# Rotary embedding in a fused FFN-attention-FFN kernel: the half swap moved from matmul to DMA for chunks 1 to 4

## The edit

For the 64 keys of chunks 1 to 4 the two 32-row halves of each head are now swapped by four DMAs on SyncE's queue, from `raw` into new buffers `rr`, two of them. VectorE multiplies `rr` by the sine in place and then adds; this happens two slots after the projection where it was one. The 16 keys of chunk 0 keep the matmul swap, but their product goes to `rr` too. Projections of chunks 1 to 4 begin one slot later, layer norm tiles 4 to 7 stand two slots later, and statistics of tiles 4 to 7 are taken two slots ahead of the transposition where it was three or four. At the attention's start the weight loads wait for the second tile load where it was the third, the mask is loaded ahead of the second halves of wk and wq, and `wo` is loaded in slot 12 where it was slot 4. Five of the seven expert-weight chunks that were loaded after the barrier are loaded in slot `MAIN0 + NP + 2`, and the conversion of the expert weights begins four slots later.

```diff
 W1_EARLY = [(0, 0), (0, 1), (0, 2), (0, 3), (0, 6), (0, 7), (1, 0), (1, 1), (1, 2)]
-W1_LATE = [(h, k) for h in range(2) for k in range(KC) if (h, k) not in W1_EARLY]
+W1_PAIRS = [(1, k) for k in range(3, KC)]
+W1_LATE = [(0, 4), (0, 5)]
 GROUPS = [(0, 4), (4, 4), (8, 4), (12, 4), (16, 2)]
...
-_u = MAIN0 + 4
+_u = MAIN0 + 5
 for _x in sorted([("k", c, d) for c in range(1, 5) for d in range(8)]
...
     while any(y[0] == "wo" for y in DENSE.get(_u, [])) or len(DENSE.get(_u, [])) >= (
-            2 if _u < MAIN0 + 10 else 1):
+            2 if _u < MAIN0 + 11 else 1):
         _u += 1
...
+def by_dma(key):
...
+    return key[0] in "kq" and key[1] > 0
...
 ROPE = {}
...
         if _x[0] in "kq":
-            ROPE.setdefault(_u + 1, []).append(_x)
+            ROPE.setdefault(_u + (2 if by_dma(_x) else 1), []).append(_x)
 R_ORD = {}
...
-LN_AT = [-1, 1, 3, 5, 12, 13, 14, 15] + [MAIN0 + s for s in (8, 13, 18, 23, 30, 37, 45, 53, 66, 76)]
+LN_AT = [-1, 1, 3, 5, 14, 15, 16, 17] + [MAIN0 + s for s in (8, 13, 18, 23, 30, 37, 45, 53, 66, 76)]
 LN_SLOT = {u: t for t, u in enumerate(LN_AT)}
...
     for _x in ROPE.get(_u, []):
-        AX_ORD[_x] = len(AX_ORD)
+        if not by_dma(_x):
+            AX_ORD[_x] = len(AX_ORD)
+SW_CNT = {}
+for _x in sorted(R_ORD, key=lambda x: R_ORD[x]):
+    if by_dma(_x):
+        SW_CNT[_x] = 64 * (1 + sum(1 for y in SW_CNT if R_ORD[y] % 2 == R_ORD[_x] % 2))
...
     s_t1 = sem("rope_cos")
+    s_sw = ring("halves_swapped", 2)
     s_ax = sem("aux_matmul")
...
     x2 = [at(f"x2_{i}", 196608 + i * 4096, [128, D], F32) for i in range(2)]
...
+    rr = [at(f"rr{i}", 204800 + i * 1024, [128, 512], BF16) for i in range(2)]
...
             t.wait_ge(s_axev, sum(1 for x in GT_SLOT if x < u)
-                      + sum(len(ROPE[x]) for x in ROPE if x < u))
+                      + sum(1 for x in ROPE if x < u for y in ROPE[x] if not by_dma(y)))
             for i in range(4):
...
             for key in ROPE.get(u, []):
-                swap(key)
+                if not by_dma(key):
+                    swap(key)
             if 0 <= j < NP:
...
-        def rotate(key):
+        def turned_part(key):
             kind, c, d = key
...
             w_ = m * 128
+            if by_dma(key):
+                v.wait_ge(s_sw[i % 2], SW_CNT[key])
+                v.wait_ge(s_rp[c % 2], 32 * (c // 2 + 1))
+                mine(v.tensor_tensor(rr[i % 2][:, 0:w_], rr[i % 2][:, 0:w_],
+                                     rsn[c % 2][:, f0:f0 + w_], ALU.mult))
+                return
+            v.wait_ge(s_ax, AX_ORD[key] + 1)
+            v.wait_ge(s_rp[c % 2], 32 * (c // 2 + 1))
+            if i >= 2:
+                v.wait_ge(s_ro, i - 1)
+            v.tensor_tensor(rr[i % 2][:, 0:w_], p_a[:, 0:w_], rsn[c % 2][:, f0:f0 + w_], ALU.mult
+                            ).then_inc(s_axev, 1)
...
+        def rotate(key):
+            kind, c, d = key
+            t0, m = span_of(key)
+            i = R_ORD[key]
+            w_ = m * 128
             last = t0 + m - 1
-            rr = raw[i % 4][:, 0:w_]
-            v.wait_ge(s_ax, AX_ORD[key] + 1)
-            v.wait_ge(s_t1, i + 1)
-            v.tensor_tensor(rr, p_a[:, 0:w_], rsn[c % 2][:, f0:f0 + w_], ALU.mult
-                            ).then_inc(s_axev, 1)
             if kind == "k":
...
                     v.wait_ge(s_sc, 8 * (last - 8))
-            v.wait_ge(s_axev, AX_ORD[key] + 1)
-            v.tensor_tensor(dst, t1[i % 3][:, 0:w_], rr, ALU.add).then_inc(s_ro, 1)
+            v.wait_ge(s_t1, i + 1)
+            if by_dma(key):
+                settled()
+            else:
+                v.wait_ge(s_axev, AX_ORD[key] + 1)
+            v.tensor_tensor(dst, t1[i % 3][:, 0:w_], rr[i % 2][:, 0:w_], ALU.add).then_inc(s_ro, 1)
...
-        stat1_at = {LN_AT[x] - (4 if x >= 4 else 2): x for x in range(18)}
-        shift1_at = {LN_AT[x] - (3 if x >= 4 else 2): x for x in range(18)}
+        stat1_at = {LN_AT[x] - (4 if x >= 8 else 2): x for x in range(18)}
+        shift1_at = {LN_AT[x] - (3 if x >= 8 else 2): x for x in range(18)}
         for u in range(-14, END):
...
             for key in ROPE.get(u, []):
+                turned_part(key)
+            for key in ROPE.get(u, []):
                 rotate(key)
...
-        rstd1_at = {LN_AT[x] - (4 if x >= 4 else 2): x for x in range(18)}
+        rstd1_at = {LN_AT[x] - (4 if x >= 8 else 2): x for x in range(18)}
         norm1_at = {LN_AT[x] - 2: x for x in range(18)}
...
-        g.wait_ge(s_lx[2], 16)
+        g.wait_ge(s_lx[1], 16)
         for h in range(2):
...
                 rope_table(0)
-        g.dma_start(msk[:], biasq_d[:, :]).then_inc(s_msk, 16)
+                g.dma_start(msk[:], biasq_d[:, :]).then_inc(s_msk, 16)
         rope_table(1)
...
         for u in range(0, END):
-            if u == 4:
+            if u == 12:
                 g.dma_start(wo[:].rearrange("p (k f) -> p k f", f=D),
...
                 add_bias(bias_at[u])
-            if MAIN0 <= u < MAIN0 + 64 and u % 4 == 0:
-                i = (u - MAIN0) // 4
+            if MAIN0 + 4 <= u < MAIN0 + 68 and u % 4 == 0:
+                i = (u - MAIN0) // 4 - 1
                 g.dma_start(wbf_d[i // KC, i % KC], wexp_d[i // KC, i % KC]).then_inc(s_wcv, 16)
...
+        def swap_halves(key):
+            i, w = R_ORD[key], span_of(key)[1] * 128
+            p.wait_ge(*dense_ready(key))
+            p.wait_ge(s_ro, i - 1)
+            for b in range(4):
+                p.dma_start(rr[i % 2][32 * b:32 * b + 32, 0:w],
+                            raw[i % 4][32 * (b ^ 1):32 * (b ^ 1) + 32, 0:w]).then_inc(s_sw[i % 2], 16)
...
         def load_w1(h, k):
...
                 store_x2(store2_at[u])
+            for key in DENSE.get(u, []):
+                if by_dma(key):
+                    swap_halves(key)
             if u == MAIN0 + 119:
...
                 load_w1(*W1_EARLY[u - (MAIN0 + 119)])
+            if u == MAIN0 + NP + 2:
+                p.wait_ge(s_pv, NP)
+                for h, k in W1_PAIRS:
+                    load_w1(h, k)
         p.drain().then_inc(s_bar, 1)
```

## What the kernel has to compute

```python
def _apply_rope(x, cos, sin):
    r = ROTARY_DIM
    x_rot, x_pass = (x[..., :r], x[..., r:])
    x1, x2 = (x_rot[..., :r // 2], x_rot[..., r // 2:])
    c = cos[None, :, None, :]
    s = sin[None, :, None, :]
    out = jnp.concatenate([x1 * c - x2 * s, x1 * s + x2 * c], axis=-1)
    return jnp.concatenate([out, x_pass], axis=-1)
...
x = x + 0.5 * _L0_ffn_ref(_layernorm(x, axis=-1), L0_ffn_gate_w, L0_ffn_expert_w)
x = x + _L0_attn_ref(_layernorm(x, axis=-1), L0_attn_Wqkv, L0_attn_Wout, L0_attn_bout)
x = x + 0.5 * _L0_ffn_ref(_layernorm(x, axis=-1), L0_ffn_gate_w, L0_ffn_expert_w)
```

## The kernel as it stood

| | |
|---|---|
| time, median of 3 | 928.2 us (925.79 to 930.91) |
| profiled execution, its own time | 925.51 us |
| its span (slowest core, core 3) | 923.9 us |
| spans of all cores | 905.4 to 923.9 us |
| TensorE busy (matmul) | 714.2 us, 77% |
| VectorE busy | 521.4 us, 56% |
| ScalarE busy | 475.9 us, 52% |
| GpSimd busy | 326.9 us, 35% |
| chain that ended last, by engine | TensorE 57%, VectorE 14%, DMA 10%, issue 9%, ScalarE 4% |

### Profiler output for the unedited kernel

The page is one execution under the profiler, slowest core; times in us unless marked ns, Lnnn a source line. Parts: engine busy times, 40 slices in busy tenths (PEclk is TensorE's granted clock), DMA queues, the critical chain, the costliest instruction groups (busy, mean ns, idle before and its releaser), DMA issues.

```text
span 923.9 us, 18379 instructions; the slowest of 8 cores (905.4 to 923.9 us)
## 1 busy us (share of the span) xinstructions
PE 714.2 (77%) x5072; PEld 395.5 (43%) x5072; DVE 521.4 (56%) x1377; ACT 475.9 (52%) x782; POOL 326.9 (35%) x322
## 2 busy tenths in 40 slices
PE   5840854699397887989889988899898888239996
PEld 2110421244143444555555555455566555115553
DVE  0042731478245666666685666666667553547882
ACT  0100840156134665767766676667577674036662
POOL 1046421677322333321232311314012111448873
PEclk9875886899798999999999999999999987659999
DMA  8999994686499823686644870111101167665541
GB/s 268 240 177 229 214 171 109 213 211 182 148 183 211 160 47 85 117 153 138 137 71 116 153 156 26 45 47 53 45 24 43 33 223 279 227 247 207 194 149 50
DMA packets 35805, 133.55 MB, mean 145 GB/s; under 512 B 7296, under 2 KB 13056, under 8 KB 30464
## 3 DMA queue, kind: packets, MB, share of 16 engines
q0 software_dynamic: 24912, 79.62, 41.1%
q1 hardware_dynamic: 10800, 52.77, 16.9%
HBM read 156.90 MB, written 50.33 MB: 224 GB/s over the span
## 4 chain that ended last, share of the span: by engine, by line
PE 57%; DVE 14%; DMA 10%; issue 9%; ACT 4%; another core or an unknown queue 3%; DVEq 1%; POOL 1%; SPq 0%; ACTq 0%; POOLq 0%
PE big L437 16%; PE p_d L599 9%; PE p_d L584 6%; PE p_d L575 5%; DMA msk<-biasq 4%; PE p_a L639 4%; DVE raw L910 3%; DMA xtg<-xt 3%; PE p_t L541 3%; PE big L502 2%; PE p_s L529 2%; PE ptx L453 2%; ACT pp L1030 2%; DVE p_s L860 2%
## 5 line engine op out<-in xcount | busy, mean ns | idle before, releaser
L1217 POOL TENSOR_TENSOR t<-raw,rc 128x512 bf16<-128x512 bf16 (+2 forms) x80 | 81.3, 1017 | 357.3 <-ACT raw L1050 334.4
L437 PE MATMUL big<-w,xTs 128*128 x768 | 181.0, 390 | 26.5 <-DMA w<-wexp 23.1
L1030 ACT ACTIVATE pp<-p_s,mxn 128x384 bf16<-128x384 f32 x256 | 139.2, 583 | 88.1 <-DVE mxn L860 88.1
L860 DVE CUSTOM_DVE_ANT_0 p_s<-p_s,msk 128x384 f32<-128x384 f32 x256 | 137.5, 578 | 34.4 <-PE p_s L529 31.5
L1038 ACT COPY pT<-p_t 128x768 bf16<-128x768 bf16 x128 | 102.7, 802 | 48.8 <-PE p_t L541 48.0
L437 PEld LDWEIGHTS big<-w,xTs 128*128 128x128 bf16 x768 | 75.2, 100 | 112.9 <-issue 40.6
L820 DVE SCALAR_TENSOR_TENSOR xs<-big,xs 128x512 f32<-128x512 f32 x96 | 65.7, 690 | 64.4 <-PE big L437 60.0
L971 ACT ACTIVATE lnv<-smv,epsc 128x1 f32<-128x1 f32 x48 | 14.1, 293 | 134.5 <-DVE smv L783 92.7
L910 DVE TENSOR_TENSOR raw<-p_a,rsn 128x512 bf16<-128x512 f32 (+2 forms) x80 | 48.6, 607 | 61.4 <-PE p_a L610 61.1
L584 PE MATMUL p_d<-wv,xnT 128*128 128x512 bf16 x288 | 78.3, 424 | 1.2 <-ACT xnT L1059 1.2
L599 PE MATMUL p_d<-xnT,wk 128*128 128x512 bf16 (+1 forms) x320 | 70.4, 366 | 0.1
(11 more groups left out here) (119 smaller groups left out, 1078.5 us busy)
## 6 DMA issues: line engine op xcount, KB each, us to landing
w<-wexp POOLq DMA_DIRECT2D x16, 1024.0 KB, 40.5
wexp_bf<-wexp POOLq DMA_DIRECT2D x16, 1024.0 KB, 10.3
w<-wexp_bf SPq DMA_DIRECT2D x16, 1024.0 KB, 9.5
lx<-x SPq DMA_DIRECT2D x18, 512.0 KB, 7.7
xtg<-xt SPq DMA_DIRECT2D x4, 2048.0 KB, 17.2
x<-x SPq DMA_DIRECT2D x16, 512.0 KB, 5.4
x2d<-x SPq DMA_DIRECT2D x16, 512.0 KB, 3.5
wv<-wqkv POOLq DMA_DIRECT2D x4, 512.0 KB
```

Source lines behind the costliest of these rows:

```text
L437: mm = t.matmul(dst, lhsT, w_k[p][k][:, bass.ds(v, 512)], start=k == 0, stop=k == KC - 1)
L860: v.tensor_tensor_reduce(sc, sc, edge, 1.0, -NEG, ALU.add, ALU.min, mxn[:, i:i + 1]).then_inc(s_mx, 1)
L1030: s.activation(pp[j % 2][:, h * 384:(h + 1) * 384], p_s[:, h * 512: h * 512 + 384], AF.Exp, bias=mxn[:, i:i + 1], scale=-1.0).then_inc(s_e ...
L1217: g.tensor_tensor(t1[i % 3][:, 0:m * 128], raw[i % 4][:, 0:m * 128], rc[c % 2][:, f0:f0 + m * 128], ALU.mult).then_inc(s_t1, 1)
```

## On the chip

The kernel now needs 6.6% more time.

| | before | after |
|---|---|---|
| time, median | 927.0 us (924.41 to 930.91) | 987.4 us (984.58 to 995.35) |
| ratio after / before | | 1.0657, 95% interval 1.0615 to 1.0698 |
| span of the profiled execution | 923.9 us | 986.4 us |
| TensorE busy | 714.2 us, 77% | 712.5 us, 72% |
| VectorE busy | 521.4 us, 56% | 506.1 us, 51% |

The change made the kernel 6.6% slower, although VectorE has 15 us less to do. The page after, parts 4 to 6: the chain that ended last by engine and by line, the row of the new sine product, and DMA issues with their median us to landing.

A forecast was written before the change was run, and what follows sets the result against it. The prediction took the attention's chain to run mostly through TensorE, leaving it often for the half swap. From 928 us it took 28 saved by swaps, added 6 for late ones and took 4 for start and end: 902 us, range 882 to 926.

The forecast's parts named there:

- the price of late swaps: In the attention, swaps queued on SyncE behind 512 KB loads would sometimes miss their slot, costing 6 us.
- The way to the other side: Attention: swaps land late as a rule, VectorE stands about 1 us in 64 rotations; 952 us; slower overall had chance 0.14.
- the 40 us of saving: Attention rotations: some 40 us saved, set against 64 us of waiting if swaps land late as a rule.
- The saving of 28 us: Attention, 64 keys: swap matmul off TensorE and cheaper sine product, 0.65 us each, up to 42 us, two thirds counted.
- The sine product: VectorE in the attention: from 0.69 us out of PSUM to 0.43 us with two bf16 operands in SBUF.
- the earlier mask: Attention's start: the mask held the chain 35.9 us, but second halves of wk and wq are wanted next; 2 us saved.
- The 2 us at the end: Attention's end: fewer weight loads beside the first gathers shorten the 8.7 us wait by about 2 us.

## Looking back

### Why the prediction was wrong

**Main cause of the outcome.** The swap became a DMA of 32 KB that must land within two slots, while in the same stretch expert weights are converted by 16 DMAs of 1 MB on the same 16 engines. With the swap by DMA and 15 of the 16 conversions left out the kernel took 929.25 us, with them 987.4 us; without the swap by DMA the conversions cost nothing (929.49 us without them, 930.73 us with them on the same chip), and with the swap put back on TensorE and all the rest of the change kept the kernel took 930.21 us. So neither of the two costs anything alone; together they cost about 60 us. A swap that lands in 1.9 us at the median took up to 12.1 us beside a conversion, and VectorE waited 54.5 us for such swaps while conversions ran and 2.2 us afterwards. Since VectorE works its list in order, the masked maximum of the next slot and then TensorE stood too: from slot 16 to 72 on one core TensorE was idle for 62 us, where it had been for 23. On four of the eight cores, the slowest one among them, about 15 us of the loss came by way of one load of a layer norm tile: SyncE issued it behind the late swaps, beside two conversions, and it took 20 us to land.

**The step that failed most: the price of late swaps.** The prediction did see that swaps would be late for their slot, but put it down to SyncE's own 512 KB loads and took off 6 us; the measured price is about 60 us, about 15 of them by way of the late tile load. The loads stay in the kernel without conversions, and there VectorE's wait is 11.7 us and the longest landing 3.6 us. The conversions were in the profile before, as 16 issues of 1 MB with a median landing of 10.3 us, from GpSimd's queue, and the prediction has no term for them and no reason why. The way to the other side that it named, about 1 us of waiting in each of 64 rotations and 952 us, had late swaps as its mechanism, and its 64 us of waiting came close to the 56.7 us that VectorE waited for swaps in all. It failed by the 40 us of saving that it set against them. That the size fits is in part luck: the wait is not spread over 64 rotations but came, while conversions ran, in 15 waits of 3.6 us.

**The saving of 28 us did not exist.** The prediction read the share of the swap matmul and the sine product in the chain of waits, 0.65 us a key, and counted two thirds of it. The sine product did fall from 0.69 to 0.43 us, as forecast. But without conversions, where the swaps are mostly in time, the swap by DMA ends at 929.25 us against 929.49 us: nothing. From slot 16 to 72, where it should show best, it saves 3.8 us of 203.4 us at the median of the cores. VectorE's wait of 24.8 us for the swapped bank went, and a longer wait for the scores came (26.7 us instead of 9.8), because TensorE, busy 90% of the stretch, had little idle time to give; it got rid of 7.2 us of work itself in this stretch on one core. That only this part of the chain counts is a reading of these two traces; no run tests it by itself. And where two keys fall into one slot most of 7.5 us was lost again: eight issues held SyncE for 5.05 us there, and VectorE waited 4.6 us for the two swaps.

**The start and the end.** The prediction counted 2 us for the earlier mask, since the second halves of the weights are wanted next. The mask landed in 18.4 us where it took 35.9 us, and the first exponentials began 5.0 us sooner with the conversions in place and 8.1 us sooner with them left out of both kernels (medians of the cores). But up to slot 12 this was given back: without conversions 3.0 us of it are left, with them the changed kernel is 3.5 us behind. So it is not shown that the 2 us came. The 2 us at the end were not seen: from the last slot to the end 151.7 us pass, and 152.1 us before.

**What stays open.** That the wait passes over to the swaps through the DMA engines rests on the landing times, on the order of the packets and on the run without conversions. The bytes were not taken away while GpSimd's issuing was kept, so its part is not measured by itself. Nor is it shown why conversions in pieces of 2 KB, which landed in 25.5 us, held the swaps up for almost as long in sum (48.4 us).

### What to carry to other kernels

Before a step that every slot waits for is moved to DMA, look for the bulk transfers that run in the same stretch, of whatever queue: a median landing of 1.9 us says nothing beside a conversion, the greatest landing (12.1 us) against the slack of the slot does. Look also at what stands behind that step in the list of the engine that issues it: a load that had 22.1 us in hand before came late here. Price a saving by the engine that sets the pace of the stretch; here most of the work taken from VectorE turned into a wait for TensorE, however often it stood in the chain. And count the issues: four DMAs for a key are 2.4 us of the issuing engine.

### What was not expected of the hardware

Issuing a DMA of 32 rows of 1 KB held SyncE 0.51 to 0.59 us as a rule, so four in a row take longer than the 1.9 us in which one lands. "DMA: Bandwidth & Descriptors" of the Trainium skill says, in "Issuing engines are not separate DMA queues", that the time to initiate is usually small relative to the DMA itself; for these small DMAs the trace does not agree, since one issue is about 30% of the landing.

Conversions in pieces of 2 KB landed in 25.5 us against 9.8 us for the same bytes in 32 KB packets, and VectorE's wait for the swaps beside them was 48.4 us against 54.5 us.

The waits were followed by slower matmuls. From slot 16 to 72 on core 0 the granted clock is 0.88 of full speed after the change and 0.98 before, and TensorE's busy time rose from 182.45 to 189.84 us although it had no swaps left to do. In two of the waits this is seen directly: TensorE stood idle from 444.8 us on, waiting for the tile load, and from 488.8 us on, waiting for a swap. The granted clock was 0.5, which is 1.2 instead of 2.4 GHz, from 448.4 to 462.1 us and from 492.8 to 503.0 us, also after work had begun again (at 457.35 and 496.71 us).
